# Adding an output bias in PSUM with a two-row selection matrix instead of with GpSimd, in a two-layer mixture-of-experts kernel on eight cores

## The diff under test

The bias is no longer added by GpSimd. ScalarE scales the bias row (on all partitions) by 64 and rounds it to float16 (`bias_high`); VectorE writes the remainder over partitions 64 to 127 of that tile (`bias_low`). A float16 tile `pick` of 128x128 is zero except for rows 0 and 64; as stationary tile it makes every output row the scaled sum of the high and the low part. `experts` puts one such product per range of columns into the open sums, ahead of its wait for the experts' weights. `add_x` and `add_x1` wait for the rows of x and for nothing of GpSimd. Both layers share one float32 tile for the row as loaded, so the second load waits until the first low part is made; the two GpSimd loops of tensor additions are gone, and six small memsets are new. The declarations of the semaphores are left out below.

```diff
--- before.py
+++ after.py
@@ -37,6 +37,7 @@
 S_HW = 2.0 / S_W
 PSUM0 = 1.0 / (S_CONV * S_W)
 PSUM1 = 1.0 / S_W
+S_ROW = 64.0
 TINY = 1.1754944e-38
 MAX_THR = 0.125
 
@@ -121,7 +122,9 @@
 
         ident = sb("ident", [P, P])
         tie = sb("tie", [P, EXP, EXP])
-        brow = [sb(f"brow{i}", [P, L]) for i in range(2)]
+        brow = sb("brow", [P, L])
+        bhl = [sb(f"bhl{i}", [P, L], F16) for i in range(2)]
+        pick = [sb(f"pick{i}", [P, P], F16) for i in range(2)]
         bthr = sb("bthr", [P, 1])
         nthr = sb("nthr", [P, 1])
 
@@ -280,7 +284,7 @@
                 load_piece(p)
             load_conv(2, 0)
             load_conv(2, 1)
-            sp.dma_start(brow[0][:, :], b_l0.partition_broadcast(P)).then_inc(s_brow[0], 16)
+            sp.dma_start(brow[:, :], b_l0.partition_broadcast(P)).then_inc(s_brow[0], 16)
             load_x(0)
             for p in range(LAYER_PIECES, LAYER_PIECES + 3):
                 load_piece(p)
@@ -291,7 +295,8 @@
                 load_piece(p)
             sp.dma_start(kern_t[:, :, :], kern).then_inc(s_kern, 16)
             load_x(2)
-            sp.dma_start(brow[1][:, :], b_l1.partition_broadcast(P)).then_inc(s_brow[1], 16)
+            sp.wait_ge(s_bl, 1)
+            sp.dma_start(brow[:, :], b_l1.partition_broadcast(P)).then_inc(s_brow[1], 16)
             load_x(3)
             for p in range(LAYER_PIECES + 5, 2 * LAYER_PIECES):
                 load_piece(p)
@@ -336,6 +341,13 @@
                                         base=-e, pattern=[[-2, TILES], [0, NK]], channel_multiplier=1)\
                     .then_inc(s_zero, 1)
             nc.gpsimd.memset(ones[:, :], 1.0).then_inc(s_ones, 1)
+            for i in range(2):
+                nc.gpsimd.memset(pick[i][:, :], 0.0).then_inc(s_pick, 1)
+            pool.wait_ge(s_pick, 2)
+            for i, weight in enumerate((S_CONV * S_W / S_ROW, S_W / S_ROW)):
+                for row in (0, P // 2):
+                    nc.gpsimd.memset(pick[i][row:row + 1, :], weight).then_inc(s_pick, 1)
+            pool.wait_ge(s_pick, 6)
 
             nc.gpsimd.memset(aggh[:, :, :], 0.0).then_inc(s_agg0, 1)
             nc.gpsimd.memset(aggl[:, :, :], 0.0).then_inc(s_agg0, 1)
@@ -343,22 +355,12 @@
                 pool.dma_start(dst[:, :], src).then_inc(s_mlp, 16)
             pool.dma_start(bthr[:, :], b_thr.partition_broadcast(P)).then_inc(s_bthr, 16)
 
-            pool.wait_ge(s_brow[0], 16)
-            for t in range(TILES):
-                pool.wait_ge(s_x[t], 16)
-                nc.gpsimd.tensor_tensor(res[:, t, :], res[:, t, :], brow[0][:, :], ALU.add).then_inc(s_xb, 1)
 
             pool.wait_ge(s_mlp_act, 5)
             nc.gpsimd.affine_select(out=diag[:, :, :], in_=brow8[:, :].unsqueeze(1).broadcast_to([NB, NB, CH]),
                                     compare_op=ALU.is_equal, fill=0.0, base=0, pattern=[[-1, NB], [0, CH]],
                                     channel_multiplier=1).then_inc(s_diag, 1)
 
-            pool.wait_ge(s_brow[1], 16)
-            for t in range(TILES):
-                pool.wait_ge(s_x1, t + 1)
-                pool.wait_ge(s_x1h, t + 1)
-                pool.wait_ge(s_x1l, t + 1)
-                nc.gpsimd.tensor_tensor(res[:, t, :], res[:, t, :], brow[1][:, :], ALU.add).then_inc(s_x1b, 1)
 
         @block.scalar
         def _(act):
@@ -433,6 +435,10 @@
                 act.wait_ge(s_mlp_mm, 6)
                 nc.scalar.activation(aggb[:, :, :], mix[:, 0:NB * CH].rearrange("p (b o) -> p b o", b=NB), ACT.Copy)\
                     .then_inc(s_mlp_act, 1)
+
+            def bias_high(i):
+                act.wait_ge(s_brow[i], 16)
+                nc.scalar.activation(bhl[i][:, :], brow[:, :], ACT.Copy, scale=S_ROW).then_inc(s_bh, 1)
 
             def mixed_high():
                 act.wait_ge(s_agg, 1)
@@ -463,6 +469,7 @@
             gate_exp(0)
             split_x(2, 0)
             split_x(2, 1)
+            bias_high(0)
             expert_high(0)
             hidden0()
             x1_high(0)
@@ -486,6 +493,7 @@
                         mixed_bias()
                     if n == 3:
                         mixed_high()
+                        bias_high(1)
                     for p in extra.get(n, ()):
                         split_high(p)
                     if n + 1 < STEPS:
@@ -620,7 +628,7 @@
             def add_x(t):
 
                 dve.wait_ge(s_acc, 2 * t + 2)
-                dve.wait_ge(s_xb, t + 1)
+                dve.wait_ge(s_x[t], 16)
                 nc.vector.scalar_tensor_tensor(out=res[:, t, :], in0=acc[t % 2][:, :], scalar=PSUM0,
                                                in1=res[:, t, :], op0=ALU.mult, op1=ALU.add).then_inc(s_x1, 1)
 
@@ -631,7 +639,6 @@
             def add_x1(n):
 
                 t = tile_of(n)
-                dve.wait_ge(s_x1b, t + 1)
                 for i, (c0, c1) in enumerate(out_parts(t)):
                     dve.wait_ge(s_acc, 2 * n + i + 1)
                     cols = slice(c0, c1)
@@ -674,6 +681,12 @@
                     .then_inc(s_mlp_dve, 1)
                 dve.wait_ge(s_mlp_dve, 7)
                 nc.vector.tensor_reduce(agg[:, :, :], prod, AX.X, ALU.add).then_inc(s_agg, 1)
+
+            def bias_low(i):
+
+                dve.wait_ge(s_bh, i + 1)
+                rows = slice(P // 2, P)
+                low(bhl[i][rows, :], brow[rows, :], bhl[i][rows, :], S_ROW, s_bl)
 
             def mixed_low():
                 dve.wait_ge(s_aggh, 2)
@@ -721,6 +734,7 @@
             split_low(8)
             expert_low(0)
             context(1)
+            bias_low(0)
             split_x(2, 0)
             split_x(2, 1)
             add_x(0)
@@ -748,6 +762,7 @@
                         mixed_kernels()
                     if n == 3:
                         mixed_low()
+                        bias_low(1)
                     if n != 2:
                         for p in extra.get(n, ()):
                             split_low(p)
@@ -810,6 +825,13 @@
 
             def experts(n, cols=((0, HALF), (HALF, L))):
 
+                if n in (0, TILES):
+                    pe.wait_ge(s_bl, layer(n) + 1)
+                if n == 0:
+                    pe.wait_ge(s_pick, 6)
+                for c0, c1 in cols:
+                    nc.tensor.matmul(sums(n, c0, c1), pick[layer(n)][:, :], bhl[layer(n)][:, c0:c1],
+                                     start=False, stop=False)
                 pe.wait_ge(s_hwh, n + 1)
                 pe.wait_ge(s_hwl, n + 1)
                 if n in (0, TILES):
```

More of the change, by code:

```diff
@@ L206, in adaln_ffn @@
         s_acc = sem("s_acc")
-        s_xb = sem("s_xb")
+        s_bh = sem("s_bh")
+        s_bl = sem("s_bl")
+        s_pick = sem("s_pick")
         s_x1 = sem("s_x1")
@@ L210, in adaln_ffn @@
         s_x1l = sem("s_x1l")
-        s_x1b = sem("s_x1b")
         s_o = sem("s_o")
```

## What the kernel has to compute

```python
# layer 0
c = grouped_conv1d(x, weight, taps=9) + (cond @ c_weight.T)[:, :, None] + bias   # 64 channels, 1024 long
w = top-2 of softmax(c @ W_router.T), normalised                                 # 8 experts
x = x + (c @ W_base.T + b_base) + 2 * lora(c, lora_A, lora_B, w)                 # rank 16 each
# layer 1
att = softmax(mlp(cond))                                                         # mixes 8 kernels of 64x64
c = mixed_kernel(att) @ x + mixed_bias(att)
w = thresholded softmax(c @ W_gate.T), normalised
x = x + (c @ W_base.T + b_base) + 2 * lora(c, A_w, B_w, w)
```

## The kernel as it stood

| | |
|---|---|
| time, median of three runs | 155.22 us |
| the profiled execution: span of the slowest core | 150.9 us |
| spans of the eight cores | 147.8 to 150.9 us |
| mean granted TensorE clock, per core | 0.966 to 0.989 |
| busy: TensorE / VectorE / ScalarE / GpSimd | 134.7 / 99.6 / 50.8 / 37.2 us |

### One profiled run, no edit

The page is one execution under the profiler, slowest core; times in us unless marked ns, Lnnn a source line. Parts: engine busy times, 40 slices in busy tenths (PEclk is TensorE's granted clock), DMA queues, the critical chain, the costliest instruction groups (busy, mean ns, idle before and its releaser), DMA issues.

```text
span 150.9 us, 2471 instructions; the slowest of 8 cores (147.8 to 150.9 us)
## 1 busy us (share of the span) xinstructions
PE 134.7 (89%) x983; PEld 79.2 (52%) x983; DVE 99.6 (66%) x178; ACT 50.8 (34%) x84; POOL 37.2 (25%) x35
## 2 busy tenths in 40 slices
PE   6649998699997996389999969999999999999993
PEld 1549553256853642085464625564655465555553
DVE  0435986987887799899779986966536061626112
ACT  3338766740662800341249067040103010301000
POOL 2007887006070599146006000050000000000000
PEclk9999999999999999559999999999999999999999
DMA  3999999999999854000030000000300030003011
GB/s 88 197 289 326 328 320 315 275 311 328 327 320 267 287 196 158 0 0 0 7 139 0 0 0 0 4 0 0 136 8 0 0 139 4 2 0 139 0 74 70
DMA packets 6523, 19.07 MB, mean 126 GB/s; under 512 B 832, under 2 KB 1088, under 8 KB 6512
## 3 DMA queue, kind: packets, MB, share of 16 engines
q1 hardware_dynamic: 6336, 18.70, 38.4%
q0 software_dynamic: 176, 0.21, 0.8%
HBM read 16.81 MB, written 2.10 MB: 125 GB/s over the span
## 4 chain that ended last, share of the span: by engine, by line
PE 59%; DVE 20%; DMA 10%; issue 4%; ACT 4%; SPq 1%; DVEq 0%; ACTq 0%
PE acc L795 36%; PE mix L850 7%; PE acc L820 6%; DVE w L505 6%; DMA stage<-w_l_dram 6%; PE gat L789 5%; DMA toep<-conv_w_dram 5%; DVE xp L515 4%; DVE al L547 3%; PE mix L867 3%; DVE aggl L505 2%; DVE act L532 1%; ACT ah L382 1%; ACT w L367 1%; DVE x1l L629 1%
## 5 line engine op out<-in xcount | busy, mean ns | idle before, releaser
L795 PE MATMUL acc<-w,ah 128*128 128x512 f16 (+2 forms) x272 | 68.7, 367 | 0.0
L795 PE MATMUL acc<-w,al 128*128 128x512 f16 (+2 forms) x136 | 40.5, 369 | 0.0
L795 PEld LDWEIGHTS acc<-w,ah 128*128 128x128 f16 x272 | 24.5, 98 | 21.4 <-issue 0.8
L505 DVE SCALAR_TENSOR_TENSOR w<-stage,w 128x1160 f16<-128x1160 f32 (+1 forms) x16 | 23.8, 1501 | 2.2 <-ACT w L367 2.2
L367 ACT ACTIVATE w<-stage 128x1160 f16<-128x1160 f32 (+1 forms) x16 | 18.4, 1166 | 4.5 <-DMA stage<-w_l_dram 4.4
L850 PE MATMUL mix<-band,xp 128*128 128x128 f16 x192 | 14.5, 248 | 5.8 <-ACT aggb L434 3.3
L795 PEld LDWEIGHTS acc<-w,al 128*128 128x128 f16 x136 | 12.7, 98 | 12.8
L382 ACT ACTIVATE ah<-act 128x512 f16<-128x512 f32 x16 | 9.4, 628 | 28.3 <-DVE act L538 22.2
L361 POOL TENSOR_TENSOR res<-res,brow 128x1024 f32<-128x1024 f32 x4 | 11.3, 2830 | 30.4 <-DVE x1l L629 30.4
L789 PE MATMUL gat<-w,ah 128*128 128x136 f16 (+1 forms) x128 | 16.5, 223 | 2.3 <-DVE w L505 1.2
L850 PEld LDWEIGHTS mix<-band,xp 128*128 128x128 f16 x192 | 14.0, 114 | 6.9 <-issue 4.1
(11 more groups left out here) (110 smaller groups left out, 135.7 us busy)
## 6 DMA issues: line engine op xcount, KB each, us to landing
stage<-w_l_dram SPq DMA_DIRECT2D x8, 580.5 KB, 15.1
stage<-w_l_dram SPq DMA_DIRECT2D x8, 580.0 KB, 11.2
xc<-x_conv_dram SPq DMA_DIRECT2D x8, 258.0 KB, 8.8
res<-x_dram SPq DMA_DIRECT2D x4, 512.0 KB, 17.2
out_dram<-res SPq DMA_DIRECT2D x7, 256.0 KB, 2.2
stage<-lora_b_dram SPq DMA_DIRECT2D x2, 512.0 KB, 6.8
brow<-b_l_dram SPq DMA_DIRECT2D x2, 512.0 KB, 15.1
toep<-conv_w_dram SPq DMA_DIRECT2D x2, 256.0 KB, 5.1
```

The costliest lines, as they stand in the source:

```text
L505: return nc.vector.scalar_tensor_tensor(out=dst, in0=full, scalar=scale, in1=high, op0=ALU.mult, op1=ALU.subtract).then_inc(done, 1)
L795: nc.tensor.matmul(sums(n, c0, c1), operand(n, a, k), w[:, k, b, c0:c1], start=(k == 0 and i == 0), stop=False)
```

## Expected

VectorE was taken to set the pace in layer 0's second half, TensorE from about 90 us. The terms -5.4 - 1.4 + 0.4 + 1.7 = -4.7 us gave 150.5 us, range 147.8 to 153.4 us.

## Measured

New time over old: 0.9669, so faster.

The kernel takes 149.24 us (median of four runs, 148.43 to 149.90) where 155.22 us was measured before. Against the kernel before on the same chip the ratio is 0.9669, with a 95% interval of 0.9598 to 0.9741: faster by 3.3%. In some executions, of the kernel before and of several experiments, two or four cores have a mean granted TensorE clock of only 0.81 to 0.89 over their span and reach spans of 163 to 170 us; comparisons here leave those cores out.

The account below looks back on a forecast made before the run.

Parts of the forecast that it names:

- The main cause: Layer 0's second half: GpSimd's additions slow VectorE's weight and input splits; 11.0 us could become 4.1, gaining VectorE 6.9 us.
- the size of TensorE's gain: Step 2 of layer 0: the convolution of tile 3 starts 5.4 us earlier and runs another 1.4 us shorter.
- VectorE's two low parts: Added bias work on VectorE, about 1.2 us each: the first replaces contention around 36 us, the second is offset near 81.
- The second low part: VectorE near 81 us: its about 1.2 us roughly equals what the slowed low part of the mixed kernels gives back.
- Which additions do it: Two GpSimd additions running from 50.9 to 57.5 us slow two weight splits to 4.80 us and two input splits to 6.22.
- The price of the products: Bias products on TensorE: 0.4 us net for steps 0 to 2, step 3 in idle time, 1.7 us for layer 1.
- The way to the other side: Around 55 us, running loads and not GpSimd slow VectorE: nothing gained, 159.8 us; chance 0.06 of slower by over 2%.

## Looking back

### Why the prediction was right or wrong

**The main cause, that GpSimd's additions held up VectorE and so TensorE: right, and shown.** The forecast read it from two pairs of VectorE instructions that took 4.80 and 6.22 us beside GpSimd's additions. After the change they take 2.75 and 1.30 us. With all eight additions put back on an unused tile, so that nothing waited for their result, the kernel took 156.59 us instead of 149.24, and the mean span of a core grew by 6.2 us.
**The step that failed: the size of TensorE's gain, read from one core.** The forecast had the convolution of tile 3 begin 5.4 us earlier and run 1.4 us shorter, 0.4 us of products come off that, nothing change in step 3, and layer 1 cost 1.7 us. The starts of the lora products, which end each step's work on its sums, show what came of it (us, before and after; the mean is over the eight cores of the two profiled executions):

| | core 0 | change | mean of the cores | change | forecast |
|---|---|---|---|---|---|
| step 0 | 36.6, 37.6 | +1.0 | 35.8, 37.8 | +2.0 | |
| step 1 | 50.3, 50.5 | +0.2 | 50.0, 50.8 | +0.8 | |
| step 2 | 74.1, 68.3 | -5.8 | 72.7, 68.6 | -4.2 | -6.4 |
| step 3 | 90.2, 83.5 | -6.7 | 88.8, 83.7 | -5.1 | -6.4 |
| end | 150.9, 146.1 | -4.8 | 149.5, 146.2 | -3.3 | -4.7 |

On core 0, the slowest one, from which the forecast was read, it is nearly right: the convolution begins at 60.06 us (forecast 59.5) and takes 2.68 us (forecast 2.70), because the wait in front of it, and with it the lower clock, is gone. Over the eight cores it begins only 3.4 us earlier (60.2 instead of 63.5) and takes 2.8 us instead of 3.8, so that by step 2 the gain is 4.2 us and not 6.4. Core 0 was the one on which the convolution had started last. Of the 2.0 us in step 0, 0.4 us had built up before that step's last weights were ready.

**Put at nothing: VectorE's two low parts.** The forecast let the first be paid back around 36 us. In fact TensorE waits for it in step 0, 0.81 us on seven cores and 1.87 us on one; with the products left out it still waits 0.81 us on every core. Step 1 gives most of it back, since TensorE no longer waits there for weights from VectorE (0.95 to 1.93 us before). The second low part was expected to cost what the low part of the mixed kernels gives back near 81 us, and step 3 gained 0.9 us instead. In the kernel before an addition stood beside that low part:

```profile
80.60 2.38 POOL L361 TENSOR_TENSOR res<-res,brow 128x1024 f32<-128x1024 f32 x1 [10.20 <-DVE x1l L629]
80.34 2.92 DVE L505 SCALAR_TENSOR_TENSOR aggl<-agg,aggh 64x256 f16<-64x256 f32 x2
```

That low part (two instructions) takes 0.86 us after the change, and TensorE's wait of 1.41 us for the weights of step 3 is gone.

**Which additions do it: incomplete.** The forecast named the two that run from 50.9 to 57.5 us. With layer 0's four additions alone the kernel took 151.75 us, with all eight 156.59 us. A third, layer 1's first, lengthened the two input splits from 3.44 to 5.32 us; its effect stood in the 6.22 us that the forecast priced, under the wrong name. In the kernel before it is this row:

```profile
58.59 2.33 POOL L361 TENSOR_TENSOR res<-res,brow 128x1024 f32<-128x1024 f32 x1
```

Another near 81 us held up a low part on the way to the last lora product of layer 0, where VectorE has hardly any idle time.

**The price of the products: too small by itself.** The forecast had 0.4 us for steps 0 to 2, net of what a faster VectorE pays back, nothing for step 3, and 1.7 us for layer 1, together 2.1 us. With the products alone left out the kernel took 145.99 us instead of 149.24, and the mean span fell by 2.8 us. Layer 1's part is 1.7 us as forecast; layer 0's is 1.15 us instead of 0.4. Once VectorE is no longer held up, TensorE works from about 40 to 83 us without a longer wait, and three steps of 0.43 us then cost nearly their full length. Step 3's filled a wait of 0.50 us that is seen without it. What VectorE paid back it would have paid back without the products as well, so it belonged to the gain.

**What was left out.** The forecast looked at one core. On the four cores of the kernel before where x landed late (2, 5, 6 and 7) TensorE did not wait for `aggb` at all but for GpSimd's `diag`, 2.06 to 2.21 us, since `diag` stood behind the additions; the other four waited 1.01 to 1.35 us for `diag` and then 2.22 to 3.60 us for `aggb`. Moved to ScalarE in the kernel before, `diag` bought 0.3 us of mean span, which is within the noise; with VectorE free and only memsets on GpSimd, it cost TensorE 1.82 us on three of eight cores. The additions' removal ends both.

**The size.** Forecast were 150.5 us and a gain of 3.0%; measured were 149.24 us and 3.3% (2.6 to 4.0%). That these lie so near each other is partly luck. Of the spans of the two profiled executions the slowest fell by 3.4 us and the mean by 3.3 us, less than the 4.7 us forecast, because the core that had been read was among those with the longest waits before. Two things bring the gain of the metric up again, to 6.0 us between the medians. The slowest core stood on average 1.9 us above the mean of its execution before, and 1.3 us after. And the execution that the forecast read was a fast one: the device time of the kernel before lay 1.85 to 2.03 us above the slowest core's span in every run with both on record, so its 150.9 us go with about 152.8 us (an estimate) and not with the 155.22 us from which the forecast subtracted; other executions had a mean span of 150.4 us instead of 149.5. How much each gives can't be told from these runs. The way to the other side, that running transfers had slowed VectorE, is excluded: its splits take 2.75 and 1.30 us between 50 and 58 us with a DMA share of 0.90, and 4.80 and 6.22 us with additions beside them at 0.73.

### What to carry to other kernels

An engine that nobody waits for can still set the pace: where GpSimd reads SBUF beside VectorE instructions with two SBUF inputs, compare the longest with the shortest duration of the same VectorE instruction, and price GpSimd's work by the difference, in place of its own busy time. Move such work to TensorE if it adds to an open PSUM sum at 0.43 us per tile, and see that its first operand is ready in time (here TensorE waited 0.81 us for it), or have GpSimd write only; moving it to a stage that looks slack doesn't help if short dependent VectorE instructions are on the way there. And read more than the slowest core before naming the last wait or pricing its end: half of the cores here had another one, and the mean gain by step 2 was 4.2 us where the slowest core gained 5.8.

### What the runs showed that had not been expected

- A small VectorE instruction is held up as well as a large one. One on a 128x1 tile, with that tile as both inputs, took 1.59 us instead of 0.16 beside GpSimd's additions; those with one operand in PSUM (`hwl`, 0.28 us) and those with one input (reciprocal, 0.17 us) kept their times.
- GpSimd's addition of 128x1024 float32 takes 1.88 us when both inputs are the same tile and 2.33 us with two different ones.
- After a wait of 2.47 us TensorE went on at the lower of its two clocks, 1.2 GHz instead of 2.4, with 2.72 us for six products that otherwise take 1.29; the granted clock was 0.78 from 101 to 107 us. In the kernel before, the convolution that followed 3.27 us of waiting took 4.14 instead of 2.70 us. But a wait alone does not tell it: on core 3 of the kernel before the convolution followed 2.22 us of waiting and took 2.84 us.
- The small waits differ from core to core, as does the time at which their rows of x land: within one execution of the kernel before the convolution of tile 3 began between 61.8 and 64.9 us, and between 59.3 and 61.5 us after.
